# Narrow iterations issue the next head's scores in two halves, with layer pieces between them

## The edit

In a narrow iteration the scores of tiles 2 and 3 of the next head are issued behind the slot's second group of layer pieces, and those of tiles 0 and 1 stay ahead of it. Wide iterations and the first head of an iteration (`t == 0`) are issued as before. No other engine's instructions change.

```diff
@@ -752,13 +752,16 @@
                     layers(b, t - 0.5, B, first_layers, last_layer)
                     if t < 15 and is_a:
-                        for k in range(T // 2 if new else T):
+                        for k in range(T // 2):
                             scores(b, t + 1, k, new)
                     if t in (1, 5, 9) and is_f:
                         output_turned(b - 1, t // 4 + 1)
                     if t == 13 and is_a:
                         output_turned(b, 0)
                     layers(b, t, B, first_layers, last_layer)
+                    if t < 15 and is_a and not new:
+                        for k in range(T // 2, T):
+                            scores(b, t + 1, k, new)
```

## The computation

```python
x = x + _L0_cond_ref(x, ...)   # adapter and layer norm
x = x + _L1_cond_ref(x, ...)   # pooling
x = x + _L2_cond_ref(x, ...)   # attention, below
x = x + _L3_cond_ref(x, ...)   # adapter and layer norm
...
use_sparse = lam >= SPARSE_THRESHOLD      # one choice for each sample
scores = jnp.einsum('bhqd,bhkd->bhqk', Q, K) * scale
dense_out = jnp.einsum('bhqk,bhkd->bhqd', jax.nn.softmax(scores + bias, axis=-1), V)
Kg, Vg = K[:, :, idx], V[:, :, idx]       # 32 listed keys for each query
s_scores = jnp.einsum('bhsd,bhskd->bhsk', Q, Kg) * scale
sparse_out = jnp.einsum('bhsk,bhskd->bhsd', jax.nn.softmax(s_scores, axis=-1), Vg)
out = jnp.where(use_sparse[:, None, None, None], sparse_out, dense_out)
```

## Baseline

| | |
|---|---|
| Time, median of 3 runs | 882.12 us (876.33 to 889.62) |
| Profiled execution: its time, its span | 879.37 us, 877.5 us |
| TensorE matmul busy | 662.5 us (76%), mean granted clock 0.854 |
| VectorE busy | 624.6 us (71%) |
| ScalarE busy | 389.9 us (44%) |
| GpSimd busy | 346.8 us (40%) |

### Profiler output for the unedited kernel

One profiled execution on the slowest core, in us unless ns is written; L12 is line 12 of the kernel. 1 busy time (PEld: TensorE's weight loads), 2 busy tenths in 40 slices (PEclk: granted clock), 3 DMA queues, 4 the chain that ended last, 5 costly groups with the idle time before them and its releaser, 6 DMA issues. The chain is left out here.

```text
span 877.5 us, 11871 instructions
## 1 busy us (share of the span) xinstructions
PE 662.5 (76%) x2950; PEld 319.7 (36%) x2950; DVE 624.6 (71%) x1790; ACT 389.9 (44%) x847; POOL 346.8 (40%) x511
## 2 busy tenths in 40 slices
PE   3678477698879887885786787889887878687751
PEld 1334243344534443442332232334443444233230
DVE  5896767797788879876974575864777778877411
ACT  2253234545544664465332453652554455344412
POOL 4332325634563754484230532522564066142031
PEclk9799679879979998998886698997998989777865
DMA  6116402543551354244410223411343135201010
GB/s 187 55 48 193 139 12 98 168 92 102 170 149 51 122 174 127 62 157 153 91 37 24 86 72 92 114 36 37 108 124 116 55 129 161 74 24 44 22 45 27
DMA packets 72952, 82.92 MB, mean 94 GB/s; under 512 B 12700, under 2 KB 64676, under 8 KB 72868
## 3 DMA queue, kind: packets, MB, share of 16 engines
q1 hardware_dynamic: 68260, 80.91, 31.3%
q10 hardware_dynamic: 4608, 1.08, 0.6%
HBM read 48.01 MB, written 33.55 MB: 93 GB/s over the span
## 5 line engine op out<-in xcount | busy, mean ns | idle before, releaser
L1062 DVE CUSTOM_DVE_ANT_0 psS<-psS,unlisted 128x256 f32<-128x256 f32 x448 | 176.6, 455 | 64.2 <-PE psS L616 53.7
L808 ACT ACTIVATE prob<-psT 128x512 f32<-128x512 f32 x288 | 156.7, 592 | 111.4 <-PE psT L628 101.6
L616 PE MATMUL psS<-Ks,Qs 96*128 96x256 bf16 (+1 forms) x512 | 109.2, 317 | 85.1 <-DVE mx L1062 76.3
L1075 DVE SCALAR_TENSOR_TENSOR prob<-prob,count_t 128x1024 f32<-128x1024 f32 x112 | 156.3, 1396 | 12.1 <-ACT prob L808 11.5
L628 PE MATMUL psT<-Qs,Ks 99*128 99x512 bf16 x288 | 99.3, 419 | 35.3 <-ACT prob L808 29.2
L1405 POOL CAST nm_parts<-nm 16x128 bf16<-16x128 f32 x32 | 15.6, 486 | 260.7 <-ACT nm L931 258.7
L616 PEld LDWEIGHTS psS<-Ks,Qs 96*128 96x128 bf16 x512 | 46.9, 103 | 155.9 <-DVE mx L1062 110.5
L1062 DVE DVE_READ_ACCUMULATOR2_ANT mx<- 128x1 f32 x512 | 71.8, 140 | 0.0
L654 PE MATMUL psO<-prob,V 128*17 128x512 f32 x448 | 61.8, 674 | 0.0
L1062 DVE CUSTOM_DVE_ANT_0 psS<-psS,mask_a 128x512 f32<-128x512 f32 x64 | 43.3, 710 | 24.5 <-PE psS L616 22.1
L628 PEld LDWEIGHTS psT<-Qs,Ks 99*128 99x128 bf16 x288 | 26.6, 103 | 92.4 <-issue 62.1
(11 more groups left out here) (215 smaller groups left out, 1298.9 us busy)
## 6 DMA issues: line engine op xcount, KB each, us to landing
stacks<-parts SPq DMA_DIRECT2D x32, 384.0 KB, 3.3
Qs<-stacks SPq DMA_DIRECT2D x32, 384.0 KB, 4.1
Ks<-stacks SPq DMA_DIRECT2D x32, 384.0 KB, 5.4
stacks<-parts SPq DMA_DIRECT2D x32, 256.0 KB, 2.5
xin<-in_xt SPq DMA_DIRECT2D x8, 512.0 KB, 6.3
x_spill<-x SPq DMA_DIRECT2D x8, 512.0 KB, 2.9
stacks<-parts SPq DMA_DIRECT2D x32, 128.0 KB, 1.8
x<-x_spill SPq DMA_DIRECT2D x8, 512.0 KB, 4.1
```

Source lines behind the costliest of these rows:

```text
L616: pe.matmul(scores_at(t, wide), Qs[0:KR, h, t * P:(t + 1) * P], Ks[0:KR, h, 0:n], start=True, stop=True)\
L808: act.activation(prob_at(h, k, wide), psT[k % 2][:], ACT.Exp).then_inc(s_exp, each)
L1062: dve.tensor_tensor_reduce(s, s, mask[:, t, 0:n], 1.0, NEG, ALU.add, ALU.max, mx[:, (h // 4) % 2, h % 4, t:t + 1]).then_inc(s_max, 1)
L1075: dve.scalar_tensor_tensor(out=p, in0=p, scalar=-NEG, in1=by, op0=ALU.min, op1=ALU.mult).then_inc(s_wmul, 1)
```

## Measured

The kernel now needs 3.7% more time.

| | before | after |
|---|---|---|
| Time, median | 885.41 us (4 runs, 876.33 to 889.62) | 915.68 us (4 runs, 914.26 to 915.93) |
| Ratio, 95% interval | | 1.0374 (1.0283 to 1.0465) |
| Span of the profiled execution | 877.5 us | 914.0 us |
| VectorE's waits for scores, narrow / wide | 53.7 / 22.1 us | 107.3 / 24.9 us |
| TensorE's waits for maxima, whole span | 76.3 us | 97.1 us |

The kernel became 3.7% slower. The page of the changed kernel shows the busy times, the group of narrow maxima, the score matmuls and the wide maxima (busy, mean ns of one, then idle time just before and what ended most of it). Code lines behind the change are three higher than before, so the maxima are L1065.

The account below looks back on a forecast made before the run. The prediction took TensorE and VectorE to hold each other up in turn. From 882 us it added 11 us of VectorE delay and took off 6 us of savings, giving 887 us, range 871 to 902 us.

Parts of the forecast that it names:

- What the delay costs VectorE: Narrow iterations: third and fourth maxima come behind the layer group; 36 waits for scores grow about 1.5 us each, 54 us.
- a fifth of this reaches the end: Of VectorE's 54 us, 11 us lengthen the kernel, through a late weighting or late long VectorE layer operations.
- 4 us of saving: TensorE's wait for the second bank in narrow iterations goes: about 27 pairs at 0.16 us each.
- the earlier layer pieces: Layer pieces start 0.76 us earlier in slots where TensorE waits, shortening ScalarE's waits for them by about 2 us.
- The rival that fell: Theory B of the experiments: on TensorE, two small matmul groups with exposed fills and a lower clock cost the time.
- The strongest way to the other side: Earlier layer pieces free banks and ScalarE's chain, VectorE's delay is absorbed; a fifth to a third of 48.9 us goes.

## Looking back

### Why the prediction was wrong

**The main cause.** The change made the kernel 3.7% slower by the ratio (medians 885.4 and 915.7 us, 30 us apart) because the scores of tiles 2 and 3 came behind layer pieces in VectorE's way. VectorE works in order: it stood at tile 2, its own pieces of the other layers came late, and TensorE, which waits for VectorE's maxima before the next scores, stood in turn. VectorE's waits for narrow scores doubled, 53.7 to 107.3 us. With the split at head 4 alone, one head of sixteen, the kernel took 906.0 us against 887.5 us before, over half of the loss (ratio 1.024, interval 1.008 to 1.039); at heads 4, 6 and 7 it took 912.4 us against 886.7 us.

**What the delay costs VectorE came out right by luck.** The prediction reckoned that 36 narrow waits each grow by 1.5 us, 54 us in all. Measured: 53.6 us more, but by other waits. They rose from 36 to 67 in number, and their mean only from 1.5 to 1.6 us. VectorE stood in many slots in which it had not stood before, and these the prediction left out.

**The step that failed: that a fifth of this reaches the end.** The prediction let 11 us of 54 us through, since "TensorE is busy then". The time grew by 30 us, and the span of the profiled execution by 36.5 us. TensorE is busy at that moment, but it needs VectorE's maxima one slot later. In a traced narrow iteration VectorE's chain on the pooling layer's products (row maxima to the argument of the exponentials) ended 11.28 us after their start instead of 5.68 us, and TensorE stood 4.92 us for the next maxima, where it had stood 0.47 us. Of these 5.6 us, 2.0 us are one small operation that the delay had pushed beside an addition of GpSimd (below). The chain was late by 3 to 6 us in five narrow iterations, and with head 4 alone split it was late in the same five by as much. In the whole span TensorE's waits for maxima rose from 76.3 to 97.1 us, where the prediction held them constant but for 4 us of saving. The average of 1.5 us for each wait hid this: what matters is which slot is late. The second scores of heads 4, 6 and 7 stand right behind products of the pooling layer, and these three cost 26 us, the other twelve 15 us. With those twelve split the pooling chain is late by 0.6 us at most; where their 15 us arise stays open.

**The gain was smaller than its price.** The prediction gave the earlier layer pieces 2 us. VectorE's waits for two of their results fell by 23.0 us (30.8 to 20.7 and 21.5 to 8.6 us). How much of that is gain no run shows: in part it is only the same lateness seen from the other side, where VectorE comes later and finds the result ready. The 4 us from a second wait taken away did not show.

**The granted clock, which the prediction put at nothing.** Behind the stand of 4.92 us the trace shows a granted clock of 0.50 (the 1.2 GHz level) through 6.1 us, and two groups of layer products took 5.29 us, where at 1.00 (2.4 GHz) they took 2.84 us. The Trainium skill, in "TensorE: Matmul & The Clock Gate", under "What's actually happening", has TensorE fall to 1.2 GHz when it idles; the stand and the level behind it agree. Over the span the mean fell from 0.854 to 0.835, and TensorE was busy 18.9 us longer and idle 17.6 us longer; with head 4 alone split it was busy 20.5 us and idle 8.0 us longer. So slower work is half of the longer span in the traces, or more, though a part of it may belong to the one execution of the kernel before that was traced, which at 879.4 us was shorter than most of its others. The mean clock alone doesn't set the time: at 0.835 executions of the kernel before took 887.2 and 890.8 us, and those of the changed kernel 914.3 and 915.8 us. Nor do TensorE's waits for maxima alone: with the split and VectorE's weighting moved between the halves they were 75.9 us, as before the change, and the kernel took 904.5 us with TensorE busy for 686.6 us. How many of the 30 us the clock carries no run separates.

**The rival that fell.** Were the price TensorE's own, two small groups in place of one, all four scores in one lot behind the pieces would have restored the time. It took 914.8 us. And with VectorE's weighting between the maxima of tiles 0 and 1 and those of 2 and 3, a kernel without the split took 918.6 us and one with it 904.5 us: where VectorE has other work ahead of the second bank, no loss by the split shows.

**The strongest way to the other side**, 869 us by earlier layer pieces with VectorE's delay wholly absorbed, did not happen, because the delay was not absorbed.

### What to carry to other kernels

Two engines that hand banks back and forth in order have slack in both directions, and moving an instruction later on the producer takes the consumer's away. Before such a move, find the slots in which the consumer also carries a chain that comes back to the producer (here one slot, worth over half of the loss), and price those one by one, not by the mean wait. A wait on one engine is off the path only if the other engine doesn't need that engine's next result within the slack that is left.

### What the runs showed of the hardware that was not expected

- An operation of VectorE on 128x16 elements, `oth<-oth,m_in`, which took 0.17 us in the same iteration before, took 2.19 us when it started at 271.82 us, 0.18 us after GpSimd's addition of two 128x1024 tiles (271.64 us, 2.35 us long), and both ended at about 274.0 us. In the whole span this group went from a sum of 1.5 us to 7.5 us (8 operations). In the kernel before it was two like operations of the same chain that were slow in places, so all three groups together went only from 8.9 to 12.0 us. The Trainium skill, in "SBUF — State Buffer", under "Who interferes with whom", says that a VectorE instruction with two inputs in SBUF contends with a GpSimd instruction that reads SBUF; the two ends agree with this. The delay had pushed the small chain onto the addition, which added 2.0 us to it.
- A move of VectorE's 1.4 us weighting in front of two maxima cost the kernel before as much as the whole change under study: 918.6 against 887.5 us. What the second bank's release is worth to TensorE was not to be seen in the 0.16 us that TensorE waited for it.
